# Attention B: one VectorE reduce over two PSUM banks of scores, four banks for the scores and three for the transposed scores

**Profile.** The page is one execution under the profiler, slowest core; times in us unless marked ns, Lnnn a source line. Parts: engine busy times, 40 slices in busy tenths (PEclk is TensorE's granted clock), DMA queues, the critical chain, the costliest instruction groups (busy, mean ns, idle before and its releaser), DMA issues. The chain is left out here.

```text
span 2642.8 us, 42209 instructions
## 1 busy us (share of the span) xinstructions
PE 2301.2 (87%) x12536; PEld 1570.9 (59%) x12536; DVE 1812.3 (69%) x4044; ACT 1667.3 (63%) x3045; POOL 721.4 (27%) x992
## 2 busy tenths in 40 slices
PE   6956595657999999999999999799589999997995
PEld 3633263346778777877787878465344544444663
DVE  4888788875777677767776777542559888864523
ACT  3779587955777777777777777423226777775232
POOL 0215411542321332133214432136231000000163
PEclk9978797878999999999999999899778999999998
DMA  1011102131000000000000000412360101000124
GB/s 50 1 40 64 64 1 74 56 128 45 22 13 9 26 21 13 9 26 21 13 13 21 21 1 1 129 43 85 108 171 30 50 2 49 2 2 4 53 86 146
DMA packets 77562, 113.17 MB, mean 43 GB/s; under 512 B 23860, under 2 KB 51860, under 8 KB 74644
## 3 DMA queue, kind: packets, MB, share of 16 engines
q1 hardware_dynamic: 66776, 89.55, 10.8%
q0 software_dynamic: 10560, 20.86, 2.6%
HBM read 67.25 MB, written 39.58 MB: 40 GB/s over the span
## 5 line engine op out<-in xcount | busy, mean ns | idle before, releaser
L1425 DVE TENSOR_TENSOR aa_pt_lo<-psum,aa_pt_hi 128x512 fp32r<-128x512 f32 x544 | 350.3, 685 | 82.8 <-ACT aa_pt_hi L1355 80.2
L1900 DVE TENSOR_REDUCE ab_part_max<-psum 128x1 f32<-128x512 f32 (+3 forms) x640 | 348.0, 603 | 68.6 <-PE psum L1746 66.5
L1355 ACT ACTIVATE aa_pt_hi<-psum 128x512 fp32r<-128x512 f32 x544 | 297.2, 597 | 116.1 <-PE psum L1285 113.2
L1412 DVE CUSTOM_DVE_ANT_0 aa_prob<-psum,bias 128x512 f32<-128x512 f32 (+2 forms) x480 | 278.5, 597 | 118.4 <-PE psum L1275 99.9
L1848 ACT ACTIVATE ab_prob<-psum 128x512 f32<-128x512 f32 (+3 forms) x640 | 290.8, 544 | 91.6 <-PE psum L1775 89.0
L1239 POOL TENSOR_TENSOR x<-aa_y_out,x 128x256 f32<-128x256 f32 x256 | 188.3, 735 | 354.9 <-ACT aa_y_out L1373 310.1
L1273 PE MATMUL psum<-ka_hi,aa_q_hi 128*128 128x512 f32 (+3 forms) x640 | 268.6, 420 | 10.9 <-POOL aa_q_lo L1207 8.0
L1285 PE MATMUL psum<-ident,aa_prob 128*128 128x128 f32 x1600 | 253.0, 274 | 5.9 <-issue 4.6
L1347 ACT ACTIVATE aa_prob<-aa_prob,aa_neg_max 128x128 f32<-128x128 f32 (+11 forms) x192 | 227.9, 1188 | 43.3 <-DVE aa_neg_max L1418 41.6
L1296 PE MATMUL psum<-aa_pt_hi,c_stack 128*128 128x512 f32 x544 | 233.9, 430 | 5.9 <-ACT aa_out_t L1362 4.3
L1275 PE MATMUL psum<-ka_hi,aa_q_lo 128*128 128x512 f32 (+3 forms) x640 | 236.9, 370 | 0.0
(11 more groups left out here) (346 smaller groups left out, 4710.1 us busy)
## 6 DMA issues: line engine op xcount, KB each, us to landing
q_rows<-ixt_q_out SPq DMA_DIRECT2D x64, 256.0 KB, 2.0
aa_q_row<-q_rows SPq DMA_DIRECT2D x64, 256.0 KB, 2.6
f_back<-done SPq DMA_DIRECT2D x16, 512.0 KB, 7.8
w<-in_w SPq DMA_DIRECT2D x6, 896.0 KB, 9.8
x<-in_hidden SPq DMA_DIRECT2D x2, 2048.0 KB, 11.5
b_q_stack<-stash_q_hi SPq DMA_DIRECT2D x12, 256.0 KB, 3.8
b_k_stack<-stash_k_hi SPq DMA_DIRECT2D x12, 256.0 KB, 4.4
ixt_wq_n<-in_Wq_nope_T SPq DMA_DIRECT2D x2, 1024.0 KB, 5.1
```

Of the source, the lines that this page charges most:

```text
L1355: nc.scalar.activation(pt_hi[(TB[t] + j) % RING][:], turn_bank[(TB[t] + j) % RING], ACT.Copy).then_inc(pt_hi_done, 1)
L1412: nc.vector.tensor_tensor_reduce(prob[t % 2][h][:, c * CH:c * CH + w], score_bank[(QB[t] + h * chunks[t] + c) % 2][:, 0:w], bias[:, TRI[t] ...
L1425: nc.vector.tensor_tensor(pt_lo[ring][:], turn_bank[(TB[t] + j) % RING], pt_hi[ring][:].bitcast(F32), ALU.subtract).then_inc(pt_lo_done, 1)
L1900: nc.vector.tensor_reduce(part_max[e % 2][:, at, part:part + 1], s_bank[piece % PIECES][:, 0:w], AX.X, ALU.max).then_inc(s_used, 1)
```

**Timings so far.**

| | before |
|---|---|
| time, median of 3 runs | 2644.91 us (2644.66 to 2645.69) |
| profiled execution, its own time | 2644.66 us |
| its span | 2642.8 us |
| busy in the span: PE, DVE, ACT, POOL | 2301.2, 1812.3, 1667.3, 721.4 us |
| mean granted TensorE clock | 0.931 |
| DVE, reduces of L1900 in the whole kernel | 640, 348.0 us busy |
| ACT, exponentials of L1848 | 640, 290.8 us busy |
| window 2030 to 2330 us, six stretches of 50 us: DVE busy | 41.5, 44.1, 41.9, 43.7, 41.9, 43.7 us |
| the same stretches: ACT busy | 40.0, 34.8, 40.5, 35.7, 39.3, 36.7 us |

**Task.**

```python
def _L0_attn_b_ref(hidden_states, w_dkv, w_q, w_uk, w_uv, w_o):   # HEADS = 16, HEAD_DIM = 16
    c_kv = hidden_states @ w_dkv.T
    q = (hidden_states @ w_q.T).reshape(B, S, HEADS, HEAD_DIM)
    k = (c_kv @ w_uk.T).reshape(B, S, HEADS, HEAD_DIM)
    v = (c_kv @ w_uv.T).reshape(B, S, HEADS, HEAD_DIM)
    scores = jnp.einsum('bqhd,bkhd->bhqk', q, k) * scale
    scores = scores + alibi_bias(S)[None, None]      # -inf above the diagonal
    attn = jax.nn.softmax(scores, axis=-1)
    out = jnp.einsum('bhqk,bkhd->bqhd', attn, v).reshape(B, S, HIDDEN)
    return out @ w_o.T
```

**Change tried.** The row maxima of two heads are taken by one `tensor_reduce` over two neighbouring PSUM banks, with two maxima per row as its output. The scores take four banks, as two pairs; the transposed scores keep three (`RING` from 4 to 3). The scores of a quad are made in the order of heads 1, 0, 3, 2, and TensorE waits once for a pair of banks instead of once for each. In the list of steps one "s" follows each "t" of a quad (t0 s1 t1 s0 t2 s3 t3 s2, then the weighing), where before it was t0 t1 s0 t3 t2 s1, the weighing, s2 s3.

```diff
--- before.py
+++ after.py
@@ -1612,7 +1612,7 @@
 
     NG = HB // GB
     DEEP, LATE = 4, 5
-    RING, PIECES = 4, 3
+    RING = 3
     LEAD = 19
 
     T_QUADS = [(c, kb) for c in range(NCH) for kb in range(4 * (c + 1))]
@@ -1629,7 +1629,7 @@
         steps = []
 
         def scores(m):
-            return [("s", m, h) for h in range(GB)] if m < ALL else []
+            return [("s", m, h) for h in (1, 0, 3, 2)] if m < ALL else []
 
         def turns(m):
             return [("turn", m // NQ * NCH + ENDS.index(m % NQ))] if 0 <= m < ALL and m % NQ in ENDS else []
@@ -1638,16 +1638,14 @@
             steps += scores(m) + turns(m - 1)
         for i in range(ALL + 3):
             fresh = scores(i + LEAD)
-            for pair in ((0, 1), (3, 2)):
+            for h in range(GB):
                 if i < ALL:
-                    steps += [("t", i, h) for h in pair]
-                steps += fresh[:1]
-                fresh = fresh[1:]
+                    steps.append(("t", i, h))
+                steps += fresh[h:h + 1]
             if 1 <= i <= ALL:
                 steps += [("weigh", i - 1, h) for h in range(GB)]
                 if (i - 1) % NQ in ENDS:
                     steps.append(("keep", (i - 1) // NQ * NCH + ENDS.index((i - 1) % NQ)))
-            steps += fresh
             steps += turns(i + LEAD - 1)
             if i >= 2 and (i - 2) % NQ in ENDS and (i - 2) // NQ < NG:
                 steps.append(("flip", (i - 2) // NQ * NCH + ENDS.index((i - 2) % NQ)))
@@ -1656,7 +1654,7 @@
     STEPS = order()
     SLOT = {what: n for n, what in enumerate(w for w in STEPS if w[0] in ("t", "turn", "flip"))}
     PIECE = {what: n for n, what in enumerate(w for w in STEPS if w[0] == "s")}
-    SLOTS_USED, PIECES_USED = len(SLOT), len(PIECE)
+    SLOTS_USED, PAIRS = len(SLOT), len(PIECE) // 2
 
     with Phase(nc, "ab") as phase:
         sb, sem = phase.sb, phase.sem
@@ -1688,7 +1686,8 @@
         out_done = sem("out_done")
         x_done = sem("x_done")
 
-        s_bank, t_bank, o_bank = bank[0:PIECES], bank[PIECES:PIECES + RING], bank[7]
+        s_bank, t_bank, o_bank = bank[0:4], bank[4:4 + RING], bank[7]
+        s_pair = [psum[:, 2 * n * CH:(2 * n + 2) * CH].rearrange("p (h n) -> p h n", h=2) for n in range(2)]
         turn_bank, out_bank = bank[0:DEEP], bank[DEEP:2 * DEEP]
 
         def base(h):
@@ -1730,13 +1729,13 @@
 
                     g, (t, part) = m // NQ, S_QUADS[m % NQ]
                     w, piece = min(CH, (t + 1) * P - part * CH), PIECE[("s", m, h)]
-                    out, at = s_bank[piece % PIECES], slice(base(h), base(h) + R_MAX)
+                    out, at = s_bank[piece // 2 % 2 * 2 + h % 2], slice(base(h), base(h) + R_MAX)
                     q, k = q_stack[g % 2][h // 2], k_stack[g % 2][h // 2]
                     if m % NQ == 0:
                         pe.wait_ge(staged[g % 2], (g // 2 + 1) * STAGE * 16)
                         pe.wait_ge(same_in[g % 2], SAME_ROWS * 16)
-                    if piece >= PIECES:
-                        pe.wait_ge(s_used, piece - PIECES + 1)
+                    if piece >= 4 and piece % 2 == 0:
+                        pe.wait_ge(s_used, piece // 2 - 1)
                     diag = part == t // 4
                     if diag:
                         here = slice(base(h), base(h) + 64)
@@ -1823,7 +1822,7 @@
 
                 pe.wait_ge(w_out_in, 16)
                 pe.wait_ge(t_taken, SLOTS_USED)
-                pe.wait_ge(s_used, PIECES_USED)
+                pe.wait_ge(s_used, PAIRS)
                 for t in range(NT + 2):
                     if t < NT:
                         pe.wait_ge(o_done, t + 1)
@@ -1893,21 +1892,21 @@
                 def maxima(m, h):
 
                     (t, part), piece = S_QUADS[m % NQ], PIECE[("s", m, h)]
-                    at = 4 * h + t % 4
+                    pair, at = piece // 2, 4 * h + t % 4
                     e = m // NQ * NCH + t // 4
                     w = min(CH, (t + 1) * P - part * CH)
                     dve.wait_ge(s_ready, piece + 1)
-                    nc.vector.tensor_reduce(part_max[e % 2][:, at, part:part + 1], s_bank[piece % PIECES][:, 0:w],
+                    nc.vector.tensor_reduce(part_max[e % 2][:, at:at + 5:4, part], s_pair[pair % 2][:, :, 0:w],
                                             AX.X, ALU.max).then_inc(s_used, 1)
-                    if m % NQ in ENDS and h == GB - 1:
-                        dve.wait_ge(s_used, piece + 1)
+                    if m % NQ in ENDS and h == 2:
+                        dve.wait_ge(s_used, pair + 1)
                         if e >= 2:
                             dve.wait_ge(t_ready, SLOT[("turn", e - 2)] + 1)
                         nc.vector.tensor_reduce(row_max[e % 2][:], part_max[e % 2][:, :, 0:t // 4 + 1], AX.X,
                                                 ALU.max).then_inc(max_ready, 1)
 
                 for what in STEPS:
-                    if what[0] == "s":
+                    if what[0] == "s" and what[2] % 2 == 0:
                         maxima(*what[1:])
 
                 dve.wait_ge(t_taken, SLOTS_USED)
```

**Estimate beforehand.** The prediction took VectorE's row-maximum reduces in attention B as nearest to a limit. Savings of 3 us in leading quads and 20 us in wide quads, less 6 us for the shorter ring, gave -17 us: 2628 us, between 2608 and 2648.

**Effect.** New time over old: 1.0084, so slower.

| | before | after |
|---|---|---|
| time, median | 2649.45 us (2644.45 to 2653.95) | 2666.37 us (2659.59 to 2685.44) |
| profiled execution, its own time | 2644.66 us | 2662.50 us |
| its span | 2642.8 us | 2660.6 us |
| mean granted TensorE clock | 0.931 | 0.930 |
| DVE, row-maximum reduces | 640, 348.0 us | 320, 327.0 us |

The change makes the kernel slower: ratio 1.0084, 95% interval 1.0061 to 1.0106. The times after are also spread more widely, over 26 us where before they cover 10.

What follows compares the result with a forecast made beforehand.

Steps and rivals of the forecast that it cites:

- merged reduces are cheaper: In attention B on VectorE: a wide quad of two merged pairs takes about 2.31 us instead of 2.48, 0.17 less.
- the lead: At the start of attention B: 19 leading quads of scores alone save 0.17 us each, 3 us.
- a wide quad took 2.69 us before: In attention B: two starts lie 2.69 us apart, 0.20 of it idle; a wide quad falls to about 2.46.
- the loop through the ring takes 2.4 us: Transposed scores with three banks: the fourth matmul waits for the first exponential; loop 2.4 us, slightly above VectorE's 2.31.
- some 20 shorter: In attention B: of the 112 wide quads about 93 are left, gaining 0.22 us each, 20 us.
- ring, turns and tail cost 6 us together: Shorter ring's cost for narrow quads, turns and flips taking a ring slot, and last 19 quads without scores: estimated 6 us.

**Why the prediction was wrong.**

The prediction said 2628 us, 17 less than before; measured were 17 more.

**The main cause of the slowdown is the ring of three PSUM banks for the transposed scores.** (A quad is the same piece of the scores for the four heads of a group; it is called wide where the piece has 512 columns.) Four transposed scores are made between two weighings, so the fourth waits until ScalarE has emptied the first one's bank, and the loop from the first matmul over its exponential, the fourth matmul and the weighing to the next first matmul takes 2.59 us. It shows plainest in the tail, the last 19 quads, where no row maxima are left to find. There nine wide quads in a row took 2.59 us each and before the change 2.09 on average, and the narrow ones became slower as well: the tail took 51.9 us instead of 41.6, 10.3 of the 17.8 us by which the profiled span grew. Giving the tail alone its fourth bank back brought it to 43.4 us and the whole kernel from 16.9 us over the kernel before to 7.3 (ratio 1.0029, interval 1.0019 to 1.0039). The ring of three alone, put into the kernel before, cost 63 us, an estimated 13 of them through a lower clock in its tail.

**In the middle the pairs have a part in the loss.** The middle is what lies between the first exponential and the last reduce, where scores and transposed scores are made together; it took 366.3 us instead of 360.9. With everything else as changed but each head reduced by itself it took 360.2, although VectorE had twice the instructions. A pair is ready only when both pieces are, and VectorE waited 92.0 us for TensorE with pairs, 62.8 with single reduces and 66.5 in the kernel before. So in the middle the ring took the gain away, and the pairs made a loss of it. Of the 2.9 us that the span grew behind the tail no run shows a cause.

**That merged reduces are cheaper: right, and only the size was off.** Two merged wide reduces in a row took 2.36 us where four single ones took 2.48; 2.31 was predicted, so 0.12 us were saved for each wide quad and not 0.17. Together the reduces took 327.0 us instead of 348.0, and in the lead, the first stretch with scores alone, 1.7 us were saved (3 predicted). The Trainium skill, "VectorE: DVE Perf Modes", in its section on the trn2 errata, gives a VectorE instruction that reads PSUM 120 cycles beside its elements, at 0.96 GHz; an estimate from this page is 658 ns for 512 columns and 1192 for 1024. The trace agrees within 4%: 683 and 1221 ns.

**That a wide quad took 2.69 us before: this step failed first.** VectorE was indeed busy for 2.48 us of it, but the 2.69 came from one pair of starts. Over the 74 distances between weighings with wide scores and wide transposed scores the kernel before has a median of 2.63 us and a mean of 2.54: about 2.7 is the most frequent distance, and 20 of the 74 are below 2.35. The gain was so counted from a level 0.15 us above the mean, and multiplied by 93 quads instead of these 74.

**That the loop through the ring takes 2.4 us: the mechanism was named, but mis-sized, and this decided the sign.** The parts are 0.53 to ScalarE's start, 0.65 from there to the fourth matmul, 0.43 from it to the weighing, 0.98 for the weighing. The prediction took 0.52 for the exponential, which is the spacing of exponentials that overlap (2.07 for four); the loop goes through one alone, of 0.60, and the signal behind it. And it took 0.21 for the fourth matmul, half of the 0.42 to 0.43 us that pass from its start to the weighing. They do so in the tail too, where no score stands beside it (2381.59 to 2382.01 us). With 2.59 the middle could not win: over the same 74 distances the changed kernel has a median of 2.60 us but a mean of 2.65 (10 below 2.35, and 9 above 3.1), and the middle became 5.4 us longer instead of some 20 shorter. That this loop is the limit there is shown by leaving out half of the first exponential of each quad: ScalarE was idle in each quad anyway, and yet the stretch from the first to the last reduce fell from 403.9 to 389.1 us. The pairs are close behind, as the run with single reduces shows.

**That ring, turns and tail cost 6 us together: far too little.** The tail alone cost 10.3 us. Its length without the loop could have been read ahead of time, in the stretch of the kernel before where only ScalarE's exponentials follow each other at 2.03 us a quad.

**The clock was left out.** The times after the change spread from 2659.6 to 2685.4 us. The executions at 2674 us and above had a mean granted TensorE clock of 0.918 to 0.924, those below 2670 one of 0.926 to 0.931. No profile of the changed kernel caught a slower execution, but four other kernels with the ring of three in the tail show where the time may go. With single reduces the granted clock was 0.50 from 2370 to 2390 us, in the middle of the tail (1.2 GHz, the lower of its two levels), a wide quad there took 4.04 us instead of 2.59, and that tail took 60.0 us; in such a tail TensorE stops in each quad (0.45 us in the changed kernel). A short dip at the head of the tail is in the other profiles too: 0.77 and 0.88 from 2360 to 2370 and from 2370 to 2380 us in the kernel before, 0.66 from 2370 to 2380 us in the changed one. With four banks in the tail, where the dip was 0.68, the ten times lay within 4.6 us and their clocks at 0.928 to 0.929. The Trainium skill, "TensorE: Matmul & The Clock Gate", section "A second HAM failure mode: psum-queue depth-cycling", tells of a kernel that cycles through PSUM banks and in which short idle times between groups of matmuls let the clock swing between its two levels. The trace with single reduces has such a swing, but the granted clock rose to 1.00 again from 2400 us on with the quads at 2.59 us and their stops unchanged, so that the stops are its cause is not shown. That the longer executions of the changed kernel lose their time in the tail is inferred from this and was not seen.

**What stays open.** Whether merged reduces would win with a ring of four throughout was not tried: two pairs, four transposed scores and the sums need nine banks of the eight. The new order of the steps by itself, with three score banks and single reduces, made the kernel before 13.8 us slower, but its cost can't be carried over, since the wait that causes it (the fourth score for its bank) is gone once there are four score banks. Moving the weighing ahead of the fourth transposed score did not open the loop: the changed kernel then took 2729.49 us, 82 more than the kernel before.

**What to carry to other kernels.**

When a change takes a buffer from one ring and gives it to another, write down the loop that the smaller ring closes, with each crossing between engines at its full latency (one instruction alone plus its signal, not its share of a row), and compare it with the mean period of the stretch, not with one period. Do the same for the start and the end of the pipeline, where other engines' work is absent and the loop has nothing to hide behind. Buffers that fall free at such an end can be lent to the short ring: here this alone gave back some 10 us, and the times lay closer together.

**What the runs showed of the hardware that was not expected.**

Short stops that repeat may cost twice. In the tails with three banks TensorE stopped in each quad (0.45 us after the change). In four of the five profiled kernels with such a tail the granted clock was at 0.50 for ten microseconds or more: from 2370 to 2390 us with single reduces, from 2410 to 2450 us with the ring of three in the kernel before. In none of the three with four banks there was it so low in the tail. At 0.50 a wide quad of the tail took 4.04 us and at 1.00 it took 2.59, so the matmuls around a stop pay as well. The changed kernel itself had the stops and a full clock from 2380 to 2410 us, so the link between the stops and the clock rests on few profiles and is not shown as a cause.
